# A transformer block's two FFNs finished one expert at a time, with the last layer token-major

**Trace summary.** The page is one execution under the profiler, slowest core; times in us unless marked ns, Lnnn a source line. Parts: engine busy times, 40 slices in busy tenths (PEclk is TensorE's granted clock), DMA queues, the critical chain, the costliest instruction groups (busy, mean ns, idle before and its releaser), DMA issues.

```text
span 417.8 us, 8293 instructions
## 1 busy us (share of the span) xinstructions
PE 405.2 (97%) x2891; PEld 309.7 (74%) x2891; DVE 296.4 (71%) x1010; ACT 296.6 (71%) x815; POOL 210.6 (50%) x298
## 2 busy tenths in 40 slices
PE   7999987999999999999999999999999999999995
PEld 6767765677777777776778877777877766779783
DVE  6817488988988676998876587888677998444201
ACT  3485686888887776878885588887776889724462
POOL 5363137766686542865663456666542865411000
PEclk9999999999999999999999999999999999999999
DMA  7990610001000000010000001000000000002411
GB/s 224 254 299 1 199 54 3 0 2 51 2 2 2 0 2 2 14 37 2 2 2 2 0 2 53 1 2 2 0 2 2 1 2 1 2 2 53 149 50 51
DMA packets 24084, 15.95 MB, mean 38 GB/s; under 512 B 7086, under 2 KB 20844, under 8 KB 24044
## 3 DMA queue, kind: packets, MB, share of 16 engines
q1 hardware_dynamic: 23888, 15.37, 13.1%
q10 hardware_dynamic: 156, 0.07, 0.1%
HBM read 12.29 MB, written 1.05 MB: 32 GB/s over the span
## 4 chain that ended last, share of the span: by engine, by line
PE 82%; ACT 6%; DVE 6%; SPq 3%; DMA 2%; issue 0%
PE bank L975 16%; PE bank L959 15%; PE bank L946 14%; PE bank L984 7%; PE bank L803 6%; PE bank L874 5%; PE bank L863 5%; PE bank L804 5%; PE bank L805 5%; ACT prob L506 3%; DMA probT<-in_L_attn_W_v 2%; PE bank L907 2%; PE bank L849 1%; PE bank L823 1%; SPq L310 1%; DVE prob L701 1%
## 5 line engine op out<-in xcount | busy, mean ns | idle before, releaser
L392 POOL TENSOR_TENSOR prob<-prob,row_rec 128x128 f32<-128x128 f32 (+3 forms) x256 | 177.5, 726 | 130.9 <-DVE row_rec L708 130.8
L506 ACT ACTIVATE prob<-prob,neg_max 128x128 f32<-128x128 f32 (+3 forms) x256 | 140.6, 553 | 51.1 <-DVE neg_max L701 51.1
L701 DVE CUSTOM_DVE_ANT_0 prob<-bank,mask 128x128 f32<-128x128 f32 (+3 forms) x256 | 109.4, 484 | 12.3 <-PE bank L946 12.0
L959 PE MATMUL bank<-ident,prob 128*128 128x128 f32 x640 | 85.8, 273 | 2.5 <-DVE probT L717 2.1
L959 PEld LDWEIGHTS bank<-ident,prob 128*128 128x128 f32 x640 | 74.9, 141 | 16.0 <-DVE probT L717 2.7
L975 PE MATMUL bank<-probT,v_sb 128*64 128x256 f32 (+3 forms) x512 | 76.0, 439 | 0.0
L717 DVE COPY probT<-bank 128x512 f32<-128x512 f32 (+1 forms) x96 | 56.4, 596 | 23.4 <-PE bank L959 21.3
L975 PEld LDWEIGHTS bank<-probT,v_sb 128*64 128x64 f32 x512 | 33.9, 136 | 42.8 <-issue 38.2
L516 ACT COPY probT<-bank 128x512 f32<-128x512 f32 (+1 forms) x96 | 48.6, 513 | 15.3 <-PE bank L959 13.3
L506 ACT ACTIVATION_READ_ACCUMULATOR prob<-prob,neg_max 128x1 f32 x256 | 48.7, 190 | 0.0
L946 PE MATMUL bank<-k_hi,q_lo 64*128 64x128 f32 (+3 forms) x256 | 45.1, 346 | 0.6 <-DVE probT L717 0.4
(11 more groups left out here) (72 smaller groups left out, 558.6 us busy)
## 6 DMA issues: line engine op xcount, KB each, us to landing
w_sb<-in_L_ffn_w SPq DMA_DIRECT2D x32, 256.0 KB, 4.4
x_res<-in_L_attn_resid_stream SPq DMA_DIRECT2D x4, 256.0 KB, 3.8
xcur_hi<-xT_hi SPq DMA_DIRECT2D x4, 256.0 KB, 2.3
xcur_lo<-xT_lo SPq DMA_DIRECT2D x4, 256.0 KB, 3.0
out_x<-x_res SPq DMA_DIRECT2D x4, 256.0 KB, 2.4
probT<-in_L_attn_W_q SPq DMA_DIRECT2D x1, 512.0 KB, 7.5
probT<-in_L_attn_W_k SPq DMA_DIRECT2D x1, 512.0 KB, 9.5
probT<-in_L_attn_W_v SPq DMA_DIRECT2D x1, 512.0 KB, 7.5
```

Of the source, the lines that this page charges most:

```text
L392: pool.tensor_tensor(chunk, chunk, row_rec[:, p % 2, s:s + 1].broadcast_to([P, P * (qi + 1)]), ALU.mult).then_inc(prob_ready, 1)
L506: act.activation(chunk, chunk, ACT.Exp, bias=neg_max[:, p % 2, s:s + 1], scale=-1.0, accum_out=row_sum[:, p % 2, s:s + 1]).then_inc(exp_do ...
L701: dve.tensor_tensor_reduce(prob[:, p % 2, h, Q_AT[qi]:Q_AT[qi] + w], src, mask[:, S - w:S], -SCALE, BIG, ALU.add, ALU.min, neg_max[:, p % ...
L959: ins = pe.transpose(bank[:, at + (qi - key) * P:at + (qi - key + 1) * P], prob[:, p % 2, h, Q_AT[qi] + key * P:Q_AT[qi] + (key + 1) * P], ...
```

**Old kernel.**

- median of three runs: 419.64 us (419.38 to 421.34)
- the profiled execution: 419.58 us, span 417.8 us
- TensorE busy: 405.2 us (97% of the span)
- VectorE busy: 296.4 us (71%)
- ScalarE busy: 296.6 us (71%)
- GpSimd busy: 210.6 us (50%)
- TensorE share of the chain that ended last: 82%
- granted TensorE clock: 0.999 of full speed

**Computes.**

```python
def ffn(x):                       # x: 2048 x 128
    a = norm(x) * ln_g + ln_b
    x_attn = a @ attn_w + attn_b + x
    g = x_attn.reshape(2, 8, 128, 128)          # 2 micro batches x 8 experts x 128 tokens
    h = gelu(einsum('metd,edf->metf', g, w1) + b1)     # f = 512
    y = einsum('metf,efd->metd', h, w2) + b2
    return gelu(y @ next_w + next_b)

x = x + 0.5 * ffn(norm(x))
x = x + attention(norm(x))        # own weighted norm, 16 heads of 64, causal, softmax
x = x + 0.5 * ffn(norm(x))
```

**Modification.** The last dense layer of the FFN now runs for each expert (two tiles of 128 tokens), with the tokens as rows of its output, so that its bias is added by VectorE from a row that is the same on all partitions (`nb_row`), its GELU runs in place in `o_sb`, and the residual is added without a transpose back. The bias, GELU and residual of an expert are `next_bias`, `finish` and `residual`; for experts 6 and 7 of the first FFN the residual is GpSimd's. The second half's transposes, dense layer and adds are put in another order (`second_front`, `second_dense`, `front_staggered`), with other PSUM banks. The output is stored in eight transfers instead of four. Both parts of the projection weights are made by GpSimd, after the first FFN's norms, where ScalarE made the high part. In the first two attention steps ScalarE splits K and Q behind the fourth exp instead of the fifth, VectorE makes their low parts sooner, the first V tile is projected ahead of the first scores, and one norm moves from step 1 to step 2.

```diff
-        oT = zT[:, 0:2, :]
+        o_sb = [zT[:, i, 0:MB * P].rearrange("p (m d) -> p m d", m=MB) for i in range(2)]
...
-        X0_BANK = [banks[1], banks[3]]
-        N_BANK = [banks[4], banks[2]]
+        X0_BANK = [banks[1], banks[2]]
+        N_BANK = [banks[4], banks[3]]
         H_BANK = [banks[5:7], (banks[0], banks[7])]
         Y_BANK = [banks[1], banks[2]]
-        O_BANK = [banks[0], banks[7]]
+        O_BANK = [banks[4], banks[3], banks[0], banks[7]]
 
         x_dram = resid.rearrange("b (t p) d -> p (b t) d", p=P)
         out_dram = out.rearrange("b (t p) d -> p (b t) d", p=P)
+
+        def expert_tiles(x, e):
+
+            k, i = e // TB, e % TB
+            return x[:, k * TB + i:NT:2 * TB, :]
+
+        def resids(f, e):
+
+            return f * (E - 2) + e + 1
+
+        def o_view(e):
+
+            return O_BANK[e % TB][:, 0:MB * P].rearrange("p (m d) -> p m d", m=MB)
...
-            for n, b in enumerate((0, 2, 1, 3)):
-                sp.wait_ge(resid_done, B + n + 1)
-                sp.dma_start(out_dram[:, b * TB:(b + 1) * TB, :], x_res[:, b * TB:(b + 1) * TB, :]).then_inc(out_done, 16)
-            sp.wait_ge(out_done, 16 * B)
+            for e in range(E):
+                sp.wait_ge(resid_done, resids(1, e))
+                sp.dma_start(expert_tiles(out_dram, e), expert_tiles(x_res, e)).then_inc(out_done, 16)
+            sp.wait_ge(out_done, 16 * E)
...
+            pool.wait_ge(wproj_in, 48)
+            pool.wait_ge(normed_once, NT)
             for i in range(3):
+                pool.tensor_copy(wproj_hi[:, i, :], wproj[:, i, :]).then_inc(wsplit_hi, 1)
...
+            for e in (E - 2, E - 1):
+                pool.wait_ge(o_ready, e + 1)
+                tiles = expert_tiles(x_res, e)
+                flat = zT[:, e % 2, 0:MB * P]
+                pool.tensor_tensor(flat, flat, half_pow[:, 0:1].broadcast_to([P, MB * P]), ALU.mult).then_inc(o_halved, 1)
+                pool.wait_ge(o_halved, e - E + 3)
+                pool.tensor_tensor(tiles, tiles, o_sb[e % 2], ALU.subtract).then_inc(resid_last, 1)
...
+                def finish(e):
+
+                    n = f * E + e
+                    act.wait_ge(o_biased, n + 1)
+                    act.activation(o_sb[e % 2], o_sb[e % 2], ACT.Gelu).then_inc(o_ready, 1)
+
                 def experts(k):
                     hidden(TB * k)
                     for e in range(TB * k, TB * k + TB):
                         if e + 1 < TB * k + TB:
                             hidden(e + 1)
+                            if e > TB * k:
+                                finish(e - 1)
                         if f == 0 and e in (E - 3, E - 2):
                             act.wait_ge(xin_ready, e - (E - 3) + 1)
                             high(0 if e == E - 3 else 2)
                         if f == 0 and e == E - 1:
                             qk_high(1, k_hi, 0, C_BK, banks[5])
+                        if k == 0 and e == TB - 1:
+                            norm_affine(f, 1)
                         output(e)
-                        if f == 0 and k == 0 and e < 3:
-
-                            act.wait_ge(wproj_in, 48)
-                            act.copy(wproj_hi[:, e, :], wproj[:, e, :]).then_inc(wsplit_hi, 1)
-
-                def last_gelu(k):
-                    if f == 0 and k == 1:
-                        qk_high(2, q_hi, 0, C_BQ, banks[6])
-                    for j in range(2):
-                        n = 4 * f + 2 * k + j
-                        act.wait_ge(next_full, n + 1)
-                        if n >= 2:
-                            act.wait_ge(oback_full, n - 1)
-                        act.activation(oT[:, j, :], O_BANK[j][:], ACT.Gelu,
-                                       bias=consts[:, C_NEXTB:C_NEXTB + 1]).then_inc(o_ready, 1)
 
                 if f == 0:
                     norm_affine(0, 0)
...
                     act.activation(x0T[:, 2, :], X0_BANK[1][:], ACT.Identity, bias=consts[:, C_ATTNB:C_ATTNB + 1]
                                    ).then_inc(x0T_first, 1)
                 experts(0)
-                norm_affine(f, 1)
-                last_gelu(0)
+                finish(TB - 2)
+                finish(TB - 1)
                 experts(1)
-                last_gelu(1)
+                finish(E - 2)
+                if f == 0:
+                    qk_high(2, q_hi, 0, C_BQ, banks[6])
+                finish(E - 1)
...
-                    if g < 2 and s == 4:
+                    if g < 2 and s == 3:
                         qk_high(g * 2 + 3, k_hi, par, C_BK + nxt, K_BANK)
                         qk_high(g * 2 + 4, q_hi, par, C_BQ + nxt, Q_BANK)
...
-            def residual(f, k):
-
-                for j, b in enumerate(PAIRS_OF_SEQUENCES[k]):
-                    dve.wait_ge(oback_full, 4 * f + 2 * k + j + 1)
-                    tiles = x_res[:, b * TB:(b + 1) * TB, :].rearrange("p t d -> p (t d)")
-                    dve.scalar_tensor_tensor(tiles, O_BANK[j][:], 0.5, tiles, ALU.mult, ALU.add).then_inc(resid_done, 1)
+            def front_staggered(f, k):
+
+                def add(j, rest):
+                    cols = slice(P, S) if rest else slice(0, P)
+                    b = PAIRS_OF_SEQUENCES[k][j]
+                    dve.wait_ge(attn_full, 4 * f + 2 * k + j + 1)
+                    dve.wait_ge(x0T_ready, x0T_done(f, k, j))
+                    dve.tensor_tensor(x0T[:, b, cols], N_BANK[j][:, cols], x0T[:, b, cols], ALU.add
+                                      ).then_inc(xattn_ready, 1)
+
+                front_one(f, k, 0)
+                add(0, 0)
+                front_one(f, k, 1)
+                add(1, 0)
+                add(0, 1)
+                add(1, 1)
+
+            def next_bias(f, e):
+
+                n = f * E + e
+                dve.wait_ge(next_full, n + 1)
+                if e >= 2:
+                    dve.wait_ge(resid_done, resids(f, e - 2))
+                dve.tensor_tensor(o_sb[e % 2], o_view(e), nb_row[:].broadcast_to([P, MB, D]), ALU.add
+                                  ).then_inc(o_biased, 1)
+
+            def residual(f, e):
+
+                dve.wait_ge(o_ready, f * E + e + 1)
+                tiles = expert_tiles(x_res, e)
+                dve.scalar_tensor_tensor(tiles, o_sb[e % 2], 0.5, tiles, ALU.mult, ALU.add).then_inc(resid_done, 1)
...
             norm_once(2, 1)
+            norm_twice(2, 1)
+            dve.wait_ge(nb_in, 16)
+            next_bias(0, 0)
+            norm_twice(3, 3)
             norm_once(3, 3)
-            norm_twice(2, 1)
-            norm_twice(3, 3)
-            front(0, 1)
-            front_add(0, 1)
             residual(0, 0)
-            dve.wait_ge(resid_done, 2)
+            next_bias(0, 1)
+            residual(0, 1)
+            front_staggered(0, 1)
+            next_bias(0, 2)
+            next_bias(0, 3)
+            residual(0, 2)
+            residual(0, 3)
+            dve.wait_ge(resid_done, resids(0, TB - 1))
 
             norm_stats(4, 0)
             norm_stats(5, 2)
             norm_twice(4, 0)
             norm_twice(5, 2)
+            next_bias(0, 4)
             dve.wait_ge(xin_full, 1)
             x_affine(0, banks[3]).then_inc(xin_ready, 1)
+            residual(0, 4)
             x_low(0, 1)
+            next_bias(0, 5)
             dve.wait_ge(xin_full, 2)
             x_affine(2, banks[4]).then_inc(xin_ready, 1)
+            residual(0, 5)
             x_low(2, 2)
             qk_low(1, k_lo, k_hi, 0, C_BK, banks[5])
+            next_bias(0, 6)
+            next_bias(0, 7)
             qk_low(2, q_lo, q_hi, 0, C_BQ, banks[6])
             dve.wait_ge(bv_in, 16)
...
+            evac_v(0, 0, 0)
...
                 for s in range(CPP - 1):
                     mask_max(b, p, s)
                 reciprocals(g, p % 2, 0)
+                if g < 2:
+                    qk_low(g * 2 + 3, k_lo, k_hi, par, C_BK + nxt, K_BANK)
                 mask_max(b, p, CPP - 1)
-                if g == 0:
-                    residual(0, 1)
+                if g < 2:
+                    qk_low(g * 2 + 4, q_lo, q_hi, par, C_BQ + nxt, Q_BANK)
                 if g >= 2 and has_v(g - 1):
                     evac_v(v_place(g - 1)[1], v_place(g - 1)[0], g)
+                if g == 1:
+                    evac_pt(*before(b, p, 1), 0)
+                if g == 1:
+                    evac_v(2, 0, 1)
                 if g < 2:
-                    qk_low(g * 2 + 3, k_lo, k_hi, par, C_BK + nxt, K_BANK)
-                    qk_low(g * 2 + 4, q_lo, q_hi, par, C_BQ + nxt, Q_BANK)
-                    evac_v(2 * g, 0, g)
                     evac_first_v(g)
-                if g == 0:
-                    dve.wait_ge(resid_done, B)
                 norm = norm_work(g)
                 if norm:
                     n, nb, stage = norm
                     if stage == 0:
                         if b >= 1:
                             dve.wait_ge(out_added, 2 * b)
+                        if n == norm_of(1, 1):
```

(147 more changed lines are left out.)

**Predicted.** TensorE, busy for 97% of the span, was taken to bound the kernel. The terms 2.6 + 1.0 + 1.5 - 1.0 + 0.9 = 5.0 us took 419.6 to 414.6 us, range 411.8 to 417.9.

**Effect.** Faster: a run takes 1.4% less time than it did.

The changed kernel takes 414.48 us (median of six, 414.21 to 415.1); the kernel before took 421.09 us in the six executions that this stands against, and 419.64 us in the three told of ahead of the prediction, which are among the six. The ratio is 0.9859, with a 95% interval of 0.984 to 0.9878: faster.

The account below looks back on a forecast made before the run.

Parts of the forecast that it names:

- The transposes back to token-major go, 2.6 us: Outside the tail, three groups of eight transposes bringing the FFN output back, 0.87 us each, leave TensorE: 2.6 us gained.
- the dense layer costs the same in pieces: In the FFN, the dense layer keeps its cost: 128-wide pieces read at 0.11 us, 64 in 7.14 us.
- ScalarE's copies wait for a transfer and hold GELUs back, 1.0 us: First FFN: ScalarE's projection-weight copies push GELUs back; the split on GpSimd removes the 1.0 us TensorE lost.
- The new order of the entry closes 1.5 us of 3.5 us of waits: Attention entry: 2.0 us of 3.5 us of waits closed, less 0.5 us possibly shared with the removed transposes.
- The wait of 2.1 us, taken by its length alone: Attention entry: TensorE's wait for a probT copy, counted as 2.1 us of the 3.5 us of waits there.
- Between the halves of each FFN less matmul work covers the front's adds, 1.0 us lost: Between each FFN's halves, less matmul work covers the front's adds: 0.5 us added each, 1.0 us in all.
- The tail gains 0.9 us: After the experts: chain 3.2 us instead of 4.7, store 0.3 us shorter, 0.9 us dense work moved ahead; 0.9 us gained.
- The other side: a round trip in the expert loop that delays each GELU by 0.4 us: Expert loop: TensorE-VectorE-ScalarE round trips delay GELUs, 5.6 us over fourteen experts, giving about 420.2 us; slower given 0.06.

**Why the prediction was right, and where it was off.**

The main cause of the measured gain (414.48 against 421.09 us, ratio 0.9859) is that TensorE, which is busy for 97% of the span, has less to do and stands still less. Putting 24 transposes back on TensorE outside the tail of the changed kernel cost 2.2 us (416.68 us). Putting the old order of the attention entry back cost 2.1 us (416.57 us): with it TensorE again waits 2.1 us for a copy of the transposed probabilities, and in its profiled execution it stood idle 1.5 us longer at the entry and lost another 1.5 us to a lower clock behind that wait. GpSimd's split of the projection weights is worth 1.0 us (415.48 us with the high part made by ScalarE again). The rest, about 1.3 us (414.48 + 2.2 + 2.1 + 1.0 = 419.8 against 421.09 us), is left for the tail and what these three don't hold; since each part was put back alone, the three prices need not add up.

Point by point, of the forecast of 414.6 us from 419.6 us:

- *The transposes back to token-major go, 2.6 us; the dense layer costs the same in pieces.* Right. They cost 0.87 us per eight in both FFNs when put back, 0.7 us at the entry, 2.2 us of time in all. The dense layer of four experts took 4 x 0.44 us in pieces, as before in two long matmuls (1.72 us). The 0.11 us that the prediction read for a 128-wide piece is one entry of the profile, and a matmul shows as two: a piece takes 0.22 us. Its 0.9 us for the pieces of two experts (2 x 0.44 us) is right all the same.
- *ScalarE's copies wait for a transfer and hold GELUs back, 1.0 us.* Right in its mechanism, and 0.5 us low where it was measured from the kernel before: 1.5 us with this part of the change alone (419.71 against 421.25 us), 1.0 us when the copies went back to ScalarE in the changed kernel. With the copies on ScalarE it idles for 3.03 us until W_v has landed. TensorE's two waits for GELUs, 0.2 and 0.8 us, had made the first half of the first FFN 1.5 us longer (21.63 against 20.14 us with the split moved): a wait cost some 0.2 us more than its idle time.
- *The new order of the entry closes 1.5 us of 3.5 us of waits.* The mechanism was right, as both waits named went (1.4 us for the residual, 2.1 us for the copy), but the step left out that the new order brings waits of its own: 1.9 us for the low part of Q ahead of the first two pairs' scores, and 1.0 us for masks. TensorE's idle time at the entry fell only from 3.7 to 3.2 us. Transposes and order together, forecast at 0.9 and 1.5 us, brought 1.5 us between the two profiled executions. They overlap: put back one at a time, the transposes there cost 0.7 us and the old order 1.35 us in its two quick executions (415.8 and 415.9 us), 2.8 us in the two at 417.3 us.
- *The wait of 2.1 us, taken by its length alone.* Too low for most executions. Moving only the layernorm (and one copy) out of the way in the kernel before shortened the step from 10.8 to 8.5 us and took the time from 421.01 to 417.57 us, 3.4 us. Of that 2.1 us is the wait, by the executions of the kernel before that took 419.6 to 419.8 us, and the rest is what most of its executions lose on top. In a kernel with the same wait the trace shows TensorE's granted clock at half of full speed for the 3 us behind it; with the wait closed the clock stayed full and all times lay within 0.7 us.
- *Between the halves of each FFN less matmul work covers the front's adds, 1.0 us lost.* Wrong: nothing was lost. Where the work that ended last is followed back through the changed kernel, each piece there starts as the last one ends. Half of the front's transposes had moved ahead of the last expert's second matmul, and the 0.89 us of dense work behind the front covers VectorE's adds.
- *The tail gains 0.9 us.* It gained about half of that. From the end of the experts to that of the last residual it is 3.06 us (3.2 forecast, 4.7 before), and 0.9 us of dense work moved ahead of it, both near the forecast. But the store was forecast 0.3 us shorter. Behind the last residual the span did shrink from 2.8 to 2.45 us, and the time outside the span grew from 1.8 to 2.4 us, so the execution ends 0.3 us later behind its last residual than before. Four stores instead of eight, the last two waiting for the last residual, took 3.7 us to the end of the span, 1.8 us outside, and the kernel 415.13 us.
- *The other side: a round trip in the expert loop that delays each GELU by 0.4 us.* It didn't come. The expert loop is TensorE work without a gap, 3.9 us for an expert.

So it was luck that the sum of 5.0 us met the 4.9 us between the two profiled executions so closely: its errors cancelled. The two traces, with the dense work that moved counted where it used to stand, give these parts:

| part | forecast | measured |
|---|---|---|
| both FFNs up to the end of their experts (transposes 1.7, GELUs 1.0, adds -1.0) | 1.7 | 3.5 (2.5 and 1.0) |
| attention entry (transposes 0.9, order 1.5) | 2.4 | 1.5 |
| tail, with the time outside the span | 0.9 | 0.45 |
| start, not of the change | 0 | -0.5 |
| in all | 5.0 | 4.9 |

Against the median of the kernel before in the same set of runs the gain is 6.6 us, because that kernel's profiled execution, from which everything was worked out, was of the rarer, lower group of its times. The thirty attention steps between entry and second FFN are alike, so nothing gained at the entry was given back.

**What to carry to other kernels.**

In a kernel that TensorE bounds, count its instructions first: a choice of layout (tokens or features on the partitions) that saves eight transposes of 128x128 is worth their full 0.87 us wherever no wait follows. Price a wait of TensorE by more than its length (here 1.5 us for 1.0 us of idle time in short waits, and up to 1.5 us on top of one of 2.1 us), and when an order of work is changed to close waits, count the waits that the new order brings. Look at several executions of the kernel before forecasting from one trace: two groups of times can mean that the clock falls in some of them. When smaller stores end a kernel, compare the whole time and not the span, since here part of the gain came back outside it.

**What the runs showed of the hardware.**

**One wait of 2.1 us can lower the clock, and doesn't always.** The kernel before had its 2.1 us wait in the profiled execution and kept a granted clock of 1.00 behind it; the changed kernel with the old entry had the same wait and stood at 0.50 (1.2 GHz) from 67 to 70 us, with the same split-precision matmuls starting 0.43 us apart instead of 0.23. TensorE had been idle from 64.55 to 66.67 us, and busy for 3.8 of the 4 us before 64 us; six transposes stood on either side of the idle time (0.8 us ahead of it, 1.3 us behind), and no run separates their part from that of the wait. With the wait closed and the transposes kept the clock stayed at 1.00. Over 17 executions of the kernel before with the mean granted clock listed, twelve at 0.993 to 0.996 took 421.0 to 422.1 us and three at 0.998 and 0.999 took 419.6 to 419.8 us; two at 1.000 took 420.6 and 420.8 us, which this doesn't explain. No trace of the kernel before in its upper group was taken, so that its clock falls at this place is argued from the two kernels around it, not shown. The Trainium skill, "TensorE: Matmul & The Clock Gate", section "What's actually happening", says that the point behind the start of a kernel at which the clock rises varies from run to run. Here what varied was a fall in the middle of a kernel, with two outcomes of one wait. Its section "Loop structure matters more than you think" marks a VectorE copy out of PSUM as something that doesn't break TensorE's full clock where the next matmuls follow immediately. Here they did not follow: TensorE stood idle for 2.12 us until such a copy was done, and the clock fell.

**Time outside the span.** In the profiled executions eight stores of 128 KB left 2.4 us between the span and the time (414.65 - 412.2), four of 256 KB 1.8 us in the kernel before and in the changed kernel with four (419.58 - 417.8, 414.78 - 413.0). Over all executions it was 2.0 to 3.4 us with eight stores (2.0 to 2.1 us in the kernel with the split on ScalarE) and 1.75 to 2.3 us with four, so the two overlap; the reason is open. Half the bytes landed in 2.0 us instead of 2.4 us (medians from issue to landing). The Trainium skill, "DMA: Bandwidth & Descriptors", section "Anatomy of one DMA", puts about 2.0 us of a transfer down to fixed cost, on another issuing path than this one. Here the two medians put it at an estimated 1.6 us (2.0 us less the 0.4 us that another 128 KB took).
